# A graph network's first pass with later window adds and one comparison per line group, and its updates in four staggered parts

## What was changed

- **Lines by one comparison.** The four `hot_low` matrices of a group are made by one comparison of two broadcast operands; the edge weight moves into `hot_high`.
- **Later adds.** In the first pass the add of a sub's last super moves into the next sub, behind its first or second group of hots; the selections move a group or more earlier.
- **Staging.** ScalarE stages the next indices of a super between its evictions, instead of behind the last of a sub.
- **Updates.** Four parts (30, 30, 20 and 18 lines) instead of two halves; a part is centred, the part before it gets its variance and the one before that is divided and stored. ScalarE clears `acc` tile by tile in place of GpSimd's memset behind the last turn. "hop" and "last" store in four parts too.
- **Semaphores.** Those of a pass are cleared by GpSimd within the next update, those of an update within the next pass; the two blocks that did it are gone.

```diff
@@ update @@
-            PARTS = 2
-            cuts = [T * i // PARTS for i in range(PARTS + 1)]
+            cuts = [0, 3 * PER_BANK, 6 * PER_BANK, 8 * PER_BANK, T]
+            PARTS = len(cuts) - 1
...
                         if not first:
-                            pool.wait_ge(acc_turned, len(tiles))
-                            pool.memset(acc[:, :], 0.0)
+                            pool.dma_reset(range(gathered[0].num, gathered[-1].num + 1))
+                            for signal in (*in_round, *in_dense):
+                                pool.sem_clear(signal)
...
+                    def centre(part):
+                        c0, c1 = cuts[part], cuts[part + 1]
+                        xs, hs = x_sb[:, c0:c1, :], h_sb[:, c0:c1, :]
+                        total, mean, _var = (stats[:, k, c0:c1] for k in range(3))
+                        step(dve.tensor_reduce(total, xs, AX.X, ALU.add))
+                        step(dve.tensor_scalar(mean, total, 1.0 / D, None, ALU.mult))
+                        dve.tensor_tensor(hs, xs, mean.unsqueeze(2).to_broadcast([Q, c1 - c0, D]), ALU.subtract)\
+                            .then_inc(centred, 1)
+
+                    def spread(part):
+                        c0, c1 = cuts[part], cuts[part + 1]
+                        var = stats[:, 2, c0:c1]
+                        dve.wait_ge(squared, part + 1)
+                        step(dve.tensor_reduce(var, scratch[:, c0:c1, :], AX.X, ALU.add))
+                        dve.tensor_scalar(var, var, 1.0 / D, LN_EPS, ALU.mult, ALU.add).then_inc(var_ready, 1)
+
+                    def divide(part):
+                        c0, c1 = cuts[part], cuts[part + 1]
+                        hs = h_sb[:, c0:c1, :]
+                        std, inverse, _var = (stats[:, k, c0:c1] for k in range(3))
+                        dve.wait_ge(std_ready, part + 1)
+                        step(dve.reciprocal(inverse, std))
+                        dve.scalar_tensor_tensor(hs, hs, 0.0, inverse.unsqueeze(2).to_broadcast([Q, c1 - c0, D]),
+                                                 ALU.max, ALU.mult).then_inc(rows_ready, 1)
+
                     for part in range(PARTS):
...
+                        centre(part)
+                        if part >= 1:
+                            spread(part - 1)
+                        if part >= 2:
+                            divide(part - 2)
                     if norm:
...
+                        divide(PARTS - 2)
+                        spread(PARTS - 1)
+                        divide(PARTS - 1)
...
+                        def clear(i):
+                            t0, t1 = tiles[i]
+                            act.wait_ge(acc_turned, i + 1)
+                            act.activation(acc[:, 0:NP].rearrange("d (p t) -> d p t", t=T)[:, :, t0:t1],
+                                           zero[:, 0:1].unsqueeze(2).to_broadcast([D, Q, t1 - t0]), ACT.Copy)
...
-            with nc.Block() as block:
-                @block.gpsimd
-                def _(pool):
-                    for signal in in_update:
-                        pool.sem_clear(signal)
-
...
@@ dense passes @@
-        def clear_dense():
-            with nc.Block() as block:
-                @block.gpsimd
-                def _(pool):
-
-                    pool.dma_reset(range(gathered[0].num, gathered[-1].num + 1))
-                    for signal in (*in_round, *in_dense):
-                        pool.sem_clear(signal)
-
...
@@ make_hots @@
+            j0 = k * PAIRS + g * BANK_PAIRS
+            wide = [P, BANK_PAIRS, P]
+            dve.tensor_tensor(hot_low[:, q % HOTS, :, :], iota[:, 0:P].unsqueeze(1).to_broadcast(wide),
+                              tables[:, 0, j0:j0 + BANK_PAIRS].unsqueeze(2).to_broadcast(wide), ALU.is_equal)
             for m in range(BANK_PAIRS):
-                j = k * PAIRS + g * BANK_PAIRS + m
-                dve.tensor_scalar(hot_low[:, q % HOTS, m, :], iota[:, 0:P], tables[:, 0, j:j + 1],
-                                  tables[:, 2, j:j + 1], ALU.is_equal, ALU.mult)
-                last = dve.tensor_scalar(hot_high[:, q % HOTS, m, :], iota[:, 0:T], tables[:, 1, j:j + 1], None,
-                                         ALU.is_equal, ALU.bypass)
+                j = j0 + m
+                last = dve.tensor_scalar(hot_high[:, q % HOTS, m, :], iota[:, 0:T], tables[:, 1, j:j + 1],
+                                         tables[:, 2, j:j + 1], ALU.is_equal, ALU.mult)
             last.then_inc(hots_made, 1)
...
@@ hot_tile (VectorE's program of a tile) @@
-                for g in range(AHEAD, GROUPS_SUB):
-                    if ahead:
-                        make_hots(dve, *next_sub(v, k), g)
...
+                late = supers_of(p, k - 1) if k > 0 else supers_of(p - 1, SUBS - 1) if p > 0 else []
+                adds = {0: late[-1:] if len(late) == 1 else [], 1: late[1:],
+                        5: supers[:1] if len(supers) == 2 else [], 7: supers[-1:] if final else []}
+                selects = dict(zip((2,) if len(supers) == 1 else (0, 2), supers))
+                for step in range(GROUPS_SUB):
+                    if step < GROUPS_SUB - AHEAD:
+                        if ahead:
+                            make_hots(dve, *next_sub(v, k), step + AHEAD)
+                    elif not last or k + 2 < SUBS:
+                        make_hots(dve, *next_sub(v, k, 2), step - (GROUPS_SUB - AHEAD))
...
+                    for n in adds.get(step, []):
+                        i, r = round_of(v, n)
+                        add_window(dve, i, r, BUILD_FIRST, before=(block_added, sums(v, k, 1)), two_banks=True)
+                        added_last = n
+                    if step in selects:
+                        select_destinations(dve, *round_of(v, selects[step]))
...
@@ evict_tile (ScalarE's program of a tile) @@
+                supers = supers_of(p, k)
+                at = dict(zip((5,) if len(supers) == 1 else (3, GROUPS_SUB - 1), supers))
                 for g in range(GROUPS_SUB):
                     if ahead:
                         evict(act, *next_sub(v, k), g)
+                    if g in at and (to_come or at[g] < (SPAN_ROUNDS - 1) * RING):
+                        stage_next(act, *round_of(v, at[g]), BUILD_FIRST)
...
-                for n in supers_of(p, k):
-                    if to_come or n < (SPAN_ROUNDS - 1) * RING:
-                        stage_next(act, *round_of(v, n), BUILD_FIRST)
```

More of the change, by code:

```diff
@@ L126, in gnn_kernel @@
         acc = sb("acc", [D, ACC])
+        zero = sb("zero", [D, 1])
         iota_now = sb("iota_now", [P, WINDOW])
@@ L209, in _ @@
                     pool.memset(acc[:, :], 0.0).then_inc(const_ready, 1)
+                    pool.memset(zero[:, :], 0.0).then_inc(const_ready, 1)
                     pool.memset(degree[:, :], 0.0).then_inc(const_ready, 1)
@@ L352, in _ @@
                             if g == 0:
-                                dve.wait_ge(const_ready, 7)
+                                dve.wait_ge(const_ready, 8)
                             step(dve.tensor_tensor(code, apart, from_end, ALU.mult))
@@ L417, in update @@
         def update(kind, first=False):
-            PARTS = 2
-            cuts = [T * i // PARTS for i in range(PARTS + 1)]
+            cuts = [0, 3 * PER_BANK, 6 * PER_BANK, 8 * PER_BANK, T]
+            PARTS = len(cuts) - 1
             tiles = [(t, min(t + PER_BANK, cuts[i + 1])) for i in range(PARTS)
                      for t in range(cuts[i], cuts[i + 1], PER_BANK)]
+            parts_out = sum(2 + (c < LAST_T) for c in cuts[:-1])
             norm = kind != "hop" and kind != "last"
@@ L467, in _ @@
                                                       x_sb[:, :, :], ALU.mult, ALU.add))
-                    i = 0
-                    for part in range(PARTS):
[L470 to L497, removed]
-                            dve.sem_inc(rows_ready, 1)
@@ L499, in _ @@
-                    if norm:
[L500 to L515, removed]
@@ L517, in update, with add @@
-                if norm:
+                    def add(i):
+                        t0, t1 = tiles[i]
+                        new = banks[4 + i % 4][0:Q, 0:(t1 - t0) * D].rearrange("p (t d) -> p t d", d=D)
+                        xs = x_sb[:, t0:t1, :]
+                        dve.wait_ge(acc_turned, i + 1)
+                        if kind == "project":
+                            step(dve.tensor_tensor(scratch[:, t0:t1, :], new, bias_sb[0:Q, :].unsqueeze(1)
+                                                   .to_broadcast([Q, t1 - t0, D]), ALU.add))
+                            dve.sem_inc(acc_used, 1)
+                            step(dve.scalar_tensor_tensor(xs, scratch[:, t0:t1, :], 0.0, xs,
+                                                          ALU.max, ALU.add))
+                        elif kind == "hop":
+                            step(dve.tensor_copy(h_sb[:, t0:t1, :], new))
+                            dve.sem_inc(acc_used, 1)
```

(93 more changed lines are left out.)

## The computation

```python
def _layernorm(x, axis=-1, eps=1e-05): ...
def spmm(h):                       # segment_sum(edge_weight[:, None] * h[src], dst, N)
    ...
h = jnp.maximum(_layernorm(x), 0.0)
x = x + relu(spmm(h @ W) + b)                      # "project"
h = jnp.maximum(_layernorm(x), 0.0)
x = x + spmm(h)                                    # "add"
h = jnp.maximum(_layernorm(x), 0.0)
x = x + spmm(spmm(h))                              # "hop", then "add"
h = jnp.maximum(_layernorm(x), 0.0)
m = relu(h[src] + edge_attr)
x = x + (1.0 + eps[0]) * h + segment_sum(m, dst, N)  # "last"
```

## The kernel as it stood

| | |
|---|---|
| time, median of 3 runs | 11763.64 us (11758.68 to 11764.3) |
| the profiled execution's own time, its span | 11761.2 us, 11759.3 us |
| mean granted TensorE clock | 0.81 |
| busy: PE, PEld, DVE, ACT, POOL | 8986.2, 6636.3, 4173.4, 2226.3, 8306.6 us |
| first pass | about 180 to 2993 us of the span |
| update "project" | about 3001 to 3080 us |

### Its profile

How to read it: one execution, slowest core, us unless ns; L and a number is a source line. 1 busy time by engine, 2 the same in 40 slices (tenths; PEclk the granted TensorE clock), 3 DMA queues, 4 the chain that set the end, 5 groups by cost and what they waited for, 6 DMA issues and landing times. The chain is left out here.

```text
span 11759.3 us, 224815 instructions
## 1 busy us (share of the span) xinstructions
PE 8986.2 (76%) x77910; PEld 6636.3 (56%) x77910; DVE 4173.4 (35%) x18356; ACT 2226.3 (19%) x5822; POOL 8306.6 (71%) x8694
## 2 busy tenths in 40 slices
PE   5999999999799998999989999934444444444444
PEld 4888888888666665666666666622222222222222
DVE  7888888888422222222222222221111111111111
ACT  3555555556100000000000000000000000000000
POOL 4666666666577776777777777677777777777776
PEclk8999999999799998999999999955555555555555
DMA  3444444444699997999989999822222222222222
GB/s 102 163 162 163 162 163 159 159 159 164 211 296 297 296 296 230 297 296 296 296 251 298 296 296 296 244 45 39 40 39 39 40 39 39 39 39 40 39 39 40
DMA packets 1159164, 1941.60 MB, mean 165 GB/s; under 512 B 172709, under 2 KB 1137268, under 8 KB 1138477
## 3 DMA queue, kind: packets, MB, share of 16 engines
q1 hardware_dynamic: 880501, 1717.33, 43.3%
q0 software_dynamic: 277280, 213.92, 11.1%
q10 hardware_dynamic: 790, 2.55, 0.1%
HBM read 1513.96 MB, written 419.16 MB: 164 GB/s over the span
## 5 line engine op out<-in xcount | busy, mean ns | idle before, releaser
L593 POOL DMA_INDIRECT rows<-h_rows,src_idx x8512 | 8099.5, 952 | 3091.8 <-issue 2470.7
L764 PE MATMUL bank<-arena,h_sb 128*48 128x224 f32 x21168 | 4080.2, 353 | 88.4 <-DMA arena<-dense 88.4
L764 PEld LDWEIGHTS bank<-arena,h_sb 128*48 128x48 f32 x21168 | 2576.9, 123 | 1435.3 <-DMA arena<-dense 88.9
L643 DVE TENSOR_TENSOR acc<-acc,bank 48x64 f32 x1064 | 228.4, 215 | 6269.8 <-PE bank L630 6125.8
L616 PE MATMUL bank<-rows,ident 128*128 128x384 f32 x808 | 662.7, 923 | 1961.5 <-DMA rows<-h_rows,src_idx 1939.3
L604 DVE TENSOR_SCALAR select<-iota_now,dst_w 128x64 f32<-128x64 f32 x8512 | 1824.8, 315 | 90.2 <-issue 59.1
L1069 ACT ACTIVATE arena<-bank 128x392 f32<-128x392 f32 x2016 | 1634.4, 931 | 1076.6 <-PE bank L1054 1017.5
L630 PEld LDWEIGHTS bank<-select,rows 128*48 128x48 f32 x17024 | 1314.1, 148 | 849.1 <-issue 773.2
L630 PE MATMUL bank<-select,rows 128*48 128x64 f32 x17024 | 1423.3, 250 | 329.7 <-ACT rows L668 271.5
L1039 DVE TENSOR_SCALAR arena<-iota,arena 128x128 f32<-128x128 f32 x4032 | 1419.1, 353 | 5.7 <-issue 4.2
L1054 PE MATMUL bank<-arena 64*128 64x98 f32 x16128 | 1247.0, 301 | 205.3 <-DVE arena L1041 169.9
(11 more groups left out here) (122 smaller groups left out, 1078.0 us busy)
## 6 DMA issues: line engine op xcount, KB each, us to landing
arena<-dense SPq DMA_DIRECT2D x1512, 784.0 KB
dense<-arena SPq DMA_DIRECT2D x144, 2744.0 KB
rows<-h_rows,src_idx POOLq DMA_INDIRECT x8512
arena<-edge_attr SPq DMA_DIRECT2D x402, 192.0 KB, 2.5
h_rows<-h_sb SPq DMA_DIRECT2D x10, 1176.0 KB
x_sb<-x ACTq DMA_DIRECT2D x1, 2058.0 KB
out<-x_sb SPq DMA_DIRECT2D x2, 1029.0 KB
arena<-dst SPq DMA_DIRECT2D x3, 512.0 KB
```

The lines of the kernel that those rows point to most:

```text
L593: pool.indirect_dma_start(rows[:, r, j, :], None, h_dram[:, :], bass.IndirectOffsetOnAxis(ap=src_idx[:, r, j:j + 1], axis=0),).then_inc(ga ...
L643: dve.tensor_tensor(window, window, banks[r % 2 if two_banks else r][0:D, 0:WINDOW], ALU.add).then_inc(added, 1)
L764: last = pe.matmul(banks[4][0:D, 0:WIDE], h_sb[:, b * LOW + l, :], piece[:, l, :, :], start=(b == 0 and l == 0), stop=(b == PIECES - 1 and ...
```

## On the chip

Change in run time: -1.8%.

The kernel after takes 11561.09 us (median of 3 runs, 11550.94 to 11566.4) against 11763.64 us before: 0.9824 of it, with a 95% interval of 0.981 to 0.9838. The time lies 27 us under the predicted 11588 us and inside the range. The profiled executions differ by a little less, 11564.6 against 11759.3 us of span.

The account below looks back on a forecast made before the run. TensorE was taken to bound three of four first-pass tiles, VectorE the fourth. Fourth tiles 100, other tiles 15 and updates 72 made 187 us off, shaded to 175: 11588 us, between 11480 and 11690.

Parts of the forecast that it names:

- The fourth tiles: First pass, 36 subs without region products, paced by VectorE: 2.8 us off each, about 100 us in all.
- the three other tiles of a span: First pass, 108 subs with region products, paced by TensorE: only its small holes can close, about 15 us off.
- the updates: Between passes: 42 us off three updates, some 15 off three lighter ones, about 3 at each of five passes; together about 72.
- the comparison: Fourth tiles: seven 512-element comparisons take 4.9 us at most instead of 28 in about 6.2 us, 1.3 us off a sub.
- the waits: Fourth tiles: moving the adds of windows behind the next sub's hots saves some 1.5 us of VectorE's wait a sub.
- The fear that TensorE's granted clock would bind next: Fourth tiles: TensorE's granted clock (0.84) may become the limit; for this 187 us off was shaded to 175.
- the tail of each of the three updates that normalize: From TensorE being done to the next pass's first loads: 31 us becomes about 17, 14 off each, 42 in three.
- the dropped block: Between passes: dropping the blocks of semaphore clears takes about 3 us off at each of five passes.
- The way to the other side: Wide comparison takes 1.8 us beside GpSimd's work, VectorE needs some 22 us every sub: about 12000 us; chance of slower 0.04.
- The stages left alone: The dense passes and the last pass: forecast not to change.

## Looking back

### Why the prediction was right, and where its sum was not

**The direction, the size and the main cause.** 175 us off were forecast and 202.5 us came off (194.7 us between the profiled executions). The main cause is the later adds: in the first pass VectorE no longer stands at an add that waits for TensorE while TensorE will soon want the next hots from VectorE. With the adds alone put back to their old places the kernel took 11665.01 us, 104 us more than with them moved. In the tiles with region products that time is mostly TensorE waiting; in the others it is TensorE busy for longer at a lower granted clock, and how the two hang together is not shown. The wide comparison alone is worth 38 us (11599.18 us without it), clearing acc on ScalarE instead of GpSimd 28.5 us (11589.63 us with the memset back), and four parts instead of two halves some 16 us in the updates. The earlier staging of indices could not be told from nothing (13 us, with overlapping intervals). In the profiled executions the first pass took 96 us more with the adds put back and 28 us more with the narrow comparisons, 124 us of the 140 us by which the change shortened it; the rest is open, and kernels with the same first pass differ by up to 8 us in it.

That the total came so near is in part luck. The fourth tiles were given 100 us, the three other tiles of a span 15 us and the updates 72 us; 81, 59 and 51 us came, so 40 us too much in two terms nearly made up for 44 us too little in the third.

**The fourth tiles: a little large in all, and split otherwise.** The prediction took the fourth tile of each span, which multiplies no region, as paced by VectorE, and gave it about 100 us: 1.3 us a sub for the comparison and 1.5 us for the waits. By the copies of finished regions in the timeline the stretch from a span's last copy to the next span's first fell from 95.5 to 85.1 us. It holds one sub of the other kind, which gained about 0.6 us, so a fourth tile gained 9.8 us, and nine of them about 81 us (the last span's tile ends in waits for gathers and gained less). With the narrow comparisons put back the stretch grew by 2.9 us, 0.7 us a sub; with the adds put back by 8.1 us, some 2 us a sub. So the comparison was sized too large there and the adds too small. What the comparison saves VectorE was about right: with the narrow ones VectorE was busy for 7.1 us more a stretch, but only 2.9 us of that went into the time. The 0.22 us that it took for an instruction of any width is a mean: before the change the next instruction starts 0.26 us behind a comparison of 128 elements and 0.18 us behind one of 98 (medians of the first pass).

How the adds act in the fourth tile was not foreseen. With them put back TensorE idles as long in the stretch as without, 15.6 us, but is busy for 77.7 us instead of 69.5 us, at a granted clock of 0.73 instead of 0.82. Before the change the clock was 0.71 to 0.79 in these stretches, after it 0.77 to 0.96. That the later adds cause it is shown by the run that puts them back; by what way they raise the clock is not shown. VectorE was busy for 20.00, 19.21 and 19.25 us of 20 in the first span's fourth tile after the change, and for 74.0 of the 85.1 us of a stretch on average, so it is near to setting the pace there still. The fear that TensorE's granted clock would bind next, for which 12 us were taken off the sum, is borne out in part: in the kernel after, the four stretches at a clock of 0.77 took 87.3 to 87.4 us, three at 0.82 to 0.90 took 83.6 to 84.8 us (the eighth, the shortest before the change too, took 79.0 us at 0.96).

**The other three tiles: the step that was mis-sized.** The prediction left 15 us for these 108 subs, since TensorE was busy 19.94 us of 20 in the window that it rested on. They gave 59 us: eleven subs took 219.3 us before and 213.1 us after, 0.56 us a sub. TensorE's own waits show what there was to have. In the three tiles of the second span before (505 to 735 us):

```profile
PE bank L1054 <- DVE arena L1041: 7.1, 14, 0.7
PE bank L1079 <- issue: 1.2, 2, 0.7
```
and after (485 to 712 us):
```profile
PE bank L664 <- DVE select L638: 1.2, 2, 0.7
PE bank L1082 <- DVE arena L1069: 0.8, 2, 0.5
```
Its waits fell from 8.3 to 2.0 us, so 6.3 us a span, and nine spans like this one would make 57 us, about what these tiles gave. The 7.1 us before were waits for hots that VectorE had not made yet; it stood at adds in that time (238 us behind TensorE's products in the nine stretches of eleven subs). With the adds put back the eleven subs took 216.7 us again, with the narrow comparisons alone 214.0 us: here too the adds count most. One window in which the pacing engine is full says that it can be full, not that it always is; the total of its waits over the stretch, 8.3 us in this span or some 75 us in nine like it, was the bound that the term needed.

**The updates: the other mis-sized step.** 72 us were forecast, 51 us came. The sum took 14 us off the tail of each of the three updates that normalize (from TensorE's last turn of acc to the next pass's first loads), and 3 us more for the dropped block, as if TensorE's turn set the pace in all of them. It does so only in "project", where a tile of ten lines takes TensorE about 4.9 us and VectorE 1.5 us; there the tail fell from 30.9 to 15.4 us and the whole update by 19.3 us. The two "add" updates gained 9.4 us each instead of 17, which makes 15 of the 21 us that lack. There a turn takes 1.2 us a tile, VectorE is busy nearly from the first tile to the last division, and cutting its work into four parts hides nothing: with two halves they took 40.4 and 39.8 us, with four 39.2 and 39.1 us. Of the 9.4 us that each gained, some 6.6 us are the memset that had held a small VectorE operation (45.9 and 45.6 us with it back), and 2.2 to 2.5 us are the dropped block of semaphore clears ahead of it (3.0 and 3.5 us from the last add to the first turn before, 0.8 and 0.9 us after; no run puts the block back). That block's 3 us were estimated well, as was the memset's hold, which the prediction had read as 6.56 us in "project".

**The way to the other side did not come.** It was feared that the wide comparison, with two broadcast operands, would be stretched to 1.8 us beside GpSimd's work. It took 679 ns on average, under the 0.70 us of the sum. GpSimd was the one that was stretched: its gathers in the first pass (200 to 2800 us) took 970 ns on average before,

```profile
L593 POOL DMA_INDIRECT rows<-h_rows,src_idx x1590 | 1543.1, 970 | 884.5 <-issue 465.5 <-ACT src_idx L574 419.0
```
and after:
```profile
L627 POOL DMA_INDIRECT rows<-h_rows,src_idx x1675 | 1821.2, 1087 | 602.2 <-issue 488.2 <-ACT src_idx L608 114.0
```
That cost next to nothing, as it came out of GpSimd's waits for indices, 419 us before and 114 us after. Only at the end of the first pass does TensorE wait for gathered rows now, 6.3 us at 2849.6 us, where it had no such wait before.

**The stages left alone stayed alone.** The dense passes moved by 1.3 us at most and the last pass by 1.1 us of 4061 us, as forecast.

### What to carry to other kernels

Before the change VectorE stood idle for 416 us at the adds of windows (300 to 2840 us), 290 us of that until TensorE had multiplied, with hots behind them in its program: put an operation that waits for another engine as late as its own reader allows, behind work that the other engine will need; here the move was worth 104 us, against 38 us for making the work itself shorter. Idle time is judged by where it stands: VectorE has no less of it after the change than before (the waits listed come to 539 and 462 us), but now at a point where VectorE is ahead and TensorE is the one at work. Before staggering a phase into parts, ask which engine sets its pace; hiding one engine's work under another's gave 11 us where TensorE did (67.8 against 79.0 us) and about 1 us where VectorE was already full.

### What the runs showed of the hardware

A GpSimd memset of 10.6 us holds some VectorE operations until it ends and lets others pass: with it back, a TENSOR_SCALAR of 30 elements took 7.45 us instead of 0.18 us, while a TENSOR_REDUCE of 1440 elements inside the same memset took its 1.65 us. It was not expected that VectorE holds up gathers the other way round: a single DMA_INDIRECT of GpSimd took 0.94 us while VectorE idled and 1.25 us or more beside the wide comparisons (L1065), up to 2.03 us in this stretch of the timeline after:

```profile
2782.02 2.03 POOL L627 DMA_INDIRECT rows<-h_rows,src_idx  x1 [0.30 <-issue]
2782.50 0.68 DVE L1065 TENSOR_TENSOR arena<-iota,arena 128x512 f32<-128x512 f32 x1
...
2789.12 0.68 DVE L1065 TENSOR_TENSOR arena<-iota,arena 128x512 f32<-128x512 f32 x1
2789.39 1.25 POOL L627 DMA_INDIRECT rows<-h_rows,src_idx  x1 [0.30 <-issue]
...
2790.68 0.67 DVE L1065 TENSOR_TENSOR arena<-iota,arena 128x512 f32<-128x512 f32 x1
2790.95 1.26 POOL L627 DMA_INDIRECT rows<-h_rows,src_idx  x1 [0.30 <-issue]
...
2795.33 0.94 POOL L627 DMA_INDIRECT rows<-h_rows,src_idx  x1 [0.30 <-issue]
```

The mean was 995 ns with the narrow comparisons put back and 970 ns before; in the five kernels with the wide one it was 1042 to 1094 ns (1087 ns in the kernel after), so it is these comparisons that stretch it. The Trainium skill ("SBUF — State Buffer", section "SBUF: two separate sides") says that VectorE and GpSimd share one pair of ports as an exclusive lock, which a VectorE operation takes when it runs in a mode with both ports, or when it reads two SBUF inputs and the GpSimd operation reads SBUF too, and that the loser blocks for the whole instruction. The trace agrees for the memset, whose end releases the held operation (10.60 us from 4421.24, and L506 from 4424.43 to 4431.88), though no row shows in which mode that operation ran; for the gathers the rows show the stretch with the two-input comparison (995 to 1087 ns), not which of the ports they waited for.
